# Products of constants in unused columns, ahead of TensorE's six waits per chunk

**Trace summary.** One profiled execution on the slowest core, in us unless ns is written; L12 is line 12 of the kernel. 1 busy time (PEld: TensorE's weight loads), 2 busy tenths in 40 slices (PEclk: granted clock), 3 DMA queues, 4 the chain that ended last, 5 costly groups with the idle time before them and its releaser, 6 DMA issues. The chain is left out here.

```text
span 13357.3 us, 159315 instructions
## 1 busy us (share of the span) xinstructions
PE 6726.2 (50%) x32248; PEld 5794.5 (43%) x32248; DVE 6474.7 (48%) x16756; ACT 1621.8 (12%) x2488; POOL 7592.6 (57%) x6452
## 2 busy tenths in 40 slices
PE   2444444444444555555555277777777633334332
PEld 1334433443434444444444266666666433333332
DVE  3433443443455555566555566666666522223224
ACT  0111111111111111111111011111111100000000
POOL 2444444444406888888888155555555356666663
PEclk7555555555555555555555588887888755555555
DMA  3222222222236666666666211111111011111111
GB/s 95 63 71 65 70 71 69 66 70 70 66 57 101 99 101 99 103 101 100 100 103 100 68 38 38 40 39 38 39 38 39 23 46 42 43 43 44 43 42 46
DMA packets 1200569, 864.24 MB, mean 65 GB/s; under 512 B 517545, under 2 KB 1034032, under 8 KB 1199863
## 3 DMA queue, kind: packets, MB, share of 16 engines
q0 software_dynamic: 386880, 430.42, 19.0%
q1 hardware_dynamic: 812380, 428.99, 13.6%
q10 hardware_dynamic: 1036, 1.96, 0.1%
HBM read 710.92 MB, written 149.65 MB: 64 GB/s over the span
## 5 line engine op out<-in xcount | busy, mean ns | idle before, releaser
L996 POOL DMA_INDIRECT sums<-sumrows,index x1612 | 2812.4, 1745 | 856.6 <-ACT sumrows L960 382.0
L512 POOL DMA_INDIRECT rows<-table,index x1612 | 1649.0, 1023 | 2062.6 <-DMA index<-in_src_batches 1586.7
L1120 POOL DMA_INDIRECT rows<-table,index x1612 | 1563.6, 970 | 1603.4 <-DMA index<-in_src_groups 1078.7
L1370 POOL DMA_INDIRECT rows<-table,index x1612 | 1567.4, 972 | 1107.1 <-DMA index<-in_src_groups 626.4
L1406 PE MATMUL psS<-hot,rows 128*128 128x128 f32 x3224 | 958.9, 464 | 1551.3 <-DMA rows<-table,index 564.1
L1406 PEld LDWEIGHTS psS<-hot,rows 128*128 128x128 f32 x3224 | 768.4, 318 | 1741.7 <-issue 870.1
L973 PE MATMUL psX<-same,hotW 128*128 128x128 f32 x3224 | 829.0, 438 | 1287.8 <-DVE hotW L906 1076.3
L648 DVE TENSOR_TENSOR ACC<-ACC,psA 128x128 f32 x1612 | 464.7, 288 | 1987.1 <-remote 951.9
L973 PEld LDWEIGHTS psX<-same,hotW 128*128 128x128 f32 x3224 | 712.9, 326 | 1404.6 <-DVE hotW L906 1179.5
L1393 DVE TENSOR_TENSOR ACC<-ACC,psS 128x128 f32 x1612 | 465.5, 289 | 1384.4 <-issue 846.4
L1245 PEld LDWEIGHTS psS<-hot,mid 128*128 128x128 f32 x6448 | 1029.4, 235 | 209.9 <-issue 152.7
(11 more groups left out here) (258 smaller groups left out, 10227.6 us busy)
## 6 DMA issues: line engine op xcount, KB each, us to landing
relB<-rel_f SPq DMA_DIRECT2D x204, 512.0 KB
win<-table SPq DMA_DIRECT2D x1612, 64.5 KB
srow<-src_f SPq DMA_DIRECT2D x403, 256.0 KB
rows<-table,index POOLq DMA_INDIRECT x4836
er<-table SPq DMA_DIRECT2D x1632, 2.0 KB
sums<-sumrows,index POOLq DMA_INDIRECT x1612
ACC<-edge_marks SPq DMA_DIRECT2D x204, 96.0 KB
radius<-in_weight_rows SPq DMA_DIRECT2D x808, 8.0 KB
```

Source lines behind the costliest of these rows:

```text
L512: nc.gpsimd.indirect_dma_start(out=rows[:, r, k, :], out_offset=None, in_=table0[:, :], in_offset=bass.IndirectOffsetOnAxis(ap=index[:, r, ...
L996: nc.gpsimd.indirect_dma_start(out=sums1[u][:, :], in_=sums[:, s, u, :], in_offset=None, compute_op=ALU.add, out_offset=bass.IndirectOffse ...
L1120: nc.gpsimd.indirect_dma_start(out=rows[:, r, u, :], out_offset=None, in_=table2[:, :], in_offset=bass.IndirectOffsetOnAxis(ap=index[:, r, ...
L1370: nc.gpsimd.indirect_dma_start(out=rows[:, r, u, :], out_offset=None, in_=table3[:, :], in_offset=bass.IndirectOffsetOnAxis(ap=index[:, r, ...
```

**Timings so far.**

| | before |
|---|---|
| median of 3 runs | 13,313.57 us (13,311.86 to 13,347.5) |
| profiled execution, its span | 13,359.1 us, 13,357.3 us |
| TensorE matmul busy, whole span | 6,726.2 us (50%) |
| VectorE busy, whole span | 6,474.7 us (48%) |
| mean granted TensorE clock, whole span | 0.586 |
| granted clock, 500 to 4,000 us | 0.52 |
| TensorE busy, 500 to 4,000 us | 1,511.67 us of 3,500 |
| TensorE idle ahead of the transposes of the six steps, 400 to 4,400 us | score 175.6, low 448.5, carryM 656.0, low and whole 164.1, carryS 156.3, weight 147.4 us; 49 chunks lie in the window, of score 48 |

**Reference program.**

```python
h = (x @ W).reshape(-1, H, F)
el = (h * attn_l).sum(-1)
er = (h * attn_r).sum(-1)
e = leaky_relu(el[src] + er[dst], 0.2)
emax = segment_max(e, dst, num_segments=N)
ee = exp(e - emax[dst])
denom = segment_sum(ee, dst, num_segments=N)
alpha = ee / denom[dst]
rst = segment_sum(h[src] * alpha[:, :, None], dst, num_segments=N)
...
```

**Change tried.** A product of the identity and 384 columns of the constants K is added. It writes columns 128 to 511 of psP, of which the kernel reads only columns 0 to 127. It stands ahead of each of the six waits of a chunk, and ahead of the first one there is also a wait for the earlier chunks' messages, s_msg, which VectorE has read psP for.

```diff
                     pe.wait_ge(s_ready, 1)
 
+                    def keep_busy():
+                        nc.tensor.matmul(psP[:, P:4 * P], ident, K[:, 0:3 * P], start=True, stop=True)
+
                     def chunk(n, g, r, s, between=lambda first, end: None):
...
                             between(2 * q, 2 * q + 2)
+                        wait_over(pe, s_msg, 2 * n)
+                        keep_busy()
                         pe.wait_ge(s_score, n + 1)
                         pe.nop(nofuse=True)
                         nc.tensor.transpose(psS[:, 0:P], score[:, :, :].rearrange("p h t -> p (h t)"), ident).then_inc(s_scoreR, 1)
                         between(8, 11)
+                        keep_busy()
                         pe.wait_ge(s_low, n + 1)
...
                         between(11, 13)
+                        keep_busy()
                         pe.wait_ge(s_carry, n + 1)
...
                         between(13, 18)
+                        keep_busy()
                         pe.wait_ge(s_lowS, n + 1)
...
                         between(18, 20)
+                        keep_busy()
                         pe.wait_ge(s_share, n + 1)
...
                         between(20, 23)
+                        keep_busy()
                         pe.wait_ge(s_alpha, n + 1)
                         pe.nop(nofuse=True)
                         nc.tensor.transpose(psP[:, 0:R0], weight[:, :], ident).then_inc(s_alphaT, 1)
```

**Outcome.** Run time went up by 0.94%.

The kernel became slower: 13,453.43 us (median of 10 runs, 13,410.97 to 13,475.44) against 13,324.54 us (10 runs, 13,282.13 to 13,355.21). The ratio is 1.0094, with a 95% interval of 1.0077 to 1.0111. That is 129 us more.

A forecast was written before the change was run, and what follows sets the result against it. VectorE was taken to set the pace of the first edge stage. Products at no direct cost and a higher clock, 1.2 us on each of 51 chunks, were to save 60 us; forecast 13,255 us, range 13,130 to 13,335.

The forecast's parts named there:

- the products end 1.7 us before their wait does and delay nothing on the chain: All six waits of a chunk: products of 1.3 us fit the shortest wait, weight, 3.0 us on average; no direct cost.
- VectorE sits in waits that the trace calls remote, 932 us in all; no TensorE speed helps there: First edge stage, while GpSimd issues its gathers: no gain possible there; only the half after the gathers can gain.
- the clock: Half of a chunk after the gathers: sums fall from 435 to about 220 ns, half the time; 1.2 us a chunk, 60 us.
- The estimate of a product: Each added product of 384 columns: 1.3 us at the low clock, 7.7 us a chunk, hidden in the waits.
- The way to the other side that was named: Sums ahead of the waits run late; filling outlasts one or two of six waits, 0.6 us each, no clock gained: 13,360 us.

**Why the prediction was wrong.**

The change made the kernel 0.94% slower (13,453 against 13,325 us). A time of 13,255 us was forecast, with a chance of 0.13 for slower.

**The main cause.** The products ahead of the first two waits of a chunk, for score and for low and top, hold up TensorE's sums while GpSimd gathers. With these two alone the kernel took 13,460 us, with all six 13,469 us and without any 13,338 us on the same chip: they are the whole loss. TensorE's record shows it idle in this stretch, but its sums complete late: the semaphore of the third sum behind the score rose 7.7 us behind the sum's recorded end on average before the change and 12.4 us after it, against 0.01 us for the sum of tile 18, in the second half of a chunk. A product is four more instructions (two weight loads, two matmuls) among that late work. The mean wait of VectorE's first add behind the score rose from 2.6 to 5.9 us, and of the first add behind low and top from 7.9 to 11.8 us.

**What failed: "the products end 1.7 us before their wait does and delay nothing on the chain".** This took the recorded end of a product for its completion, and the idle time ahead of a wait for free time. It held for the wait that was looked at, weight, which comes after the gathers: with products ahead of the last three waits alone the kernel took 0.9989 of the time before, with one ahead of the wait for carryM alone 1.0003. It was then used for all six places. For the first two it is false. The Trainium skill, page "Perfetto Trace Analysis", section "Summary: the profiler window per engine type", says that TensorE's window closes with an estimated end. This case's trace agrees, and the estimate was far off here: for sums that were recorded as done, the semaphore rose up to 15.6 us later before and up to 19.8 us later after.

**What failed: "VectorE sits in waits that the trace calls remote, 932 us in all; no TensorE speed helps there".** These waits, 932 us before, were read as VectorE's own affair, and VectorE as the engine that sets the pace. They were waits for TensorE's sums, so in this half of a chunk TensorE's late work set it. They rose to 1,077 us, and with 8 gathers in place of 32 there were none. That they were unexplained was the warning: VectorE's largest wait had no known cause in the prediction.

**Is it the columns?** No. With 4 columns in place of 384, and the same number of instructions, the first two products cost 0.64%; with 384 columns, on the same chip, 0.58%.

**Is it the gathers?** With 8 gathers a chunk in place of 32, the same six products made the kernel faster, 12,240 against 12,342 us. So the first two products did harm only where the gathers were still running.

**What held: the clock.** Forecast were 60 us by a higher clock in part of the second half. The mean granted clock from 500 to 4,000 us rose from 0.52 to 0.57. The last stretch of a chunk, from the carry's column to the next weight, fell from 13.1 to 12.6 us; 0.5 us on 50 chunks is 25 us. With the last three products alone the kernel measured 0.9989 (0.9973 to 1.0006) of the time before, which is not clear of noise. By the traces the direction was right and the term mis-sized by a factor of two: the recorded mean of a sum's product fell only from 435 to 414 ns and not to 220 in half of the places. (By its own terms, two products in five steps, 215 ns less each, half of the time, the term is 1.1 us a chunk or 55 us, and not 60.) The estimate of a product was short as well (1.3 us; it took 1.49 us), which cost nothing. The stretch behind carryM fell from 4.6 to 2.4 us, but that is time moved and not a gain: before, 16 of 47 chunks reached it with gathers still running, after none did, and with 8 gathers and no products it also took 2.4 us.

**The way to the other side that was named** was filling that outlasts its wait by 0.6 us, with 13,360 us. That the loss sits in two of the six places came true, by luck: the mechanism was another, and the size, 46 us over the time on record before, was about a third of the measured 129 us.

**What stays open.** Why TensorE's work and SyncE's instructions are late while the gathers run is not settled. Early in the gathers, TensorE's sums still came within about a microsecond, while VectorE built one-hots in between and single gathers of GpSimd took up to 2.9 us; the late ones begin when GpSimd issues a gather every 1.25 us. Whether this pace is the condition was not tried. Nor is it known whether the loss goes by the number of instructions, or why the first two products cost 0.6% on one chip and 1.0% on another; on the first of these a chunk was 2 us longer even without them (72.8 against 70.6 us).

**What to carry to other kernels.**

Before filling an engine's idle time, check that it is idle: compare the recorded end of its work with the moment at which the next engine gets it. A large wait with no named releaser can be the sign of such a gap; here it was. Filler belongs only where the two agree; here that was the second half of the chunk. Where they do not agree, making the filler smaller in columns does not help: 4 columns cost as much as 384.

**What the runs showed of the hardware.**

- During uninterrupted gathers by GpSimd, VectorE's adds of successive sums of TensorE started 3 to 5 us apart on average before the change, against some 0.5 us outside of them, and a register move of SyncE took 698 ns in place of 29 ns.
- In the same stretch a sum's semaphore rose on average 7.7 us (third sum behind the score) behind the end that TensorE's record gives, against 0.01 us for the sum of tile 18, behind the gathers.
- The loss by a product in that stretch did not depend on its columns: 4 and 384 cost the same (0.64 and 0.58%, intervals overlapping).
- 16 us in which TensorE was wholly busy by its record, mostly with products of 4 columns, left the granted clock at 0.50, the level of 1.2 GHz; with fillings of 384 columns and 8 gathers a chunk the mean of 500 to 2,600 us rose from 0.52 to 0.65.
- Chips differ: the kernel before took 13,325 to 13,340 us on some and 13,575 and 13,588 us on two others.
